# Gate logits from the cross output product and x1, and half of the rounding of the intermediates on ScalarE, in a one-core decoder layer

## The chip, the cores and the metric

The kernel runs on one core of one Trainium2 chip. The metric is the device time of one execution in microseconds (us), as the median of several runs. Engines are named as in the profile: PE is TensorE's matmuls and PEld its weight loads, DVE is VectorE, ACT is ScalarE, POOL is GpSimd, and SP is the engine that only issues DMAs here.

## The reference, cut to what matters

A post-norm decoder layer over 8 sequences of 112 tokens with 256 features, float32: causal self-attention with an ALiBi term, cross attention to a context of 375 rows per sequence, then a mixture of 8 experts (256 to 1024 to 256) of which each token takes the one with the largest gate logit.

```
x1 = layernorm(x + attention(x))
p  = softmax((x1 Wq^T + bq) (ctx Wk^T)^T / 16)
x2 = layernorm(x1 + (p (ctx Wv^T + bv)) Wo^T + bo)
top = argmax(x2 gate_w^T + gate_b + expert_bias)
out = layernorm(x2 + relu(x2 w1[top] + b1[top]) w2[top] + b2[top])
```

## The kernel before

The program is written by hand for each engine: each engine's list of instructions is in a fixed order, and engines wait for each other on named semaphores. It has three stages.

**First attention.** A loop n = 0 to 8; in turn n the scores of sequence n are made and the values of sequence n - 1 are finished. PE also does one piece of `prepare(n)` in each turn: products of weights that later stages use. `prepare(2)` makes c_x from raw Wk and bq (4 products with one moving column); `prepare(4)` transposes the gate weights into `gwT`; `prepare(5)` makes the bias `b_x` that is added to x1 (5 products, the last with a single row of ones as weights); `prepare(6)` and `prepare(7)` make `m_x`, the product of Wv and Wo, so that the cross output is one product. `prepare` is called in PE's turn after the next transposes and before the value products, so all that follows on PE comes after it.

**Second attention.** A loop n = 0 to 8, one sequence n per turn for the scores and k = n - 1 for the output. PE's order in a turn is: transposes of the probabilities (L1104), `query(n)`, the product of probabilities and context (`bank<-pcT,work`), `cross_scores(n)`, `gate(n - 3)` (`bank<-gwT,x2T`, 8 columns), the output product "out2" (`bank<-m_x,ccT`, 256 columns), `flip_x2(n - 2)` (L1033), `flip_x1(n + 1)` (L956), `flip_ctx(n + 1)` (L1025). VectorE's order is: reciprocal, `cross_max(n)` (L709), y2 = out2 times the reciprocal plus x1 and bias (L749), mean and variance (L655, L662), copy of the context (L704), one weight split (L682), x2 = (y2 - mean) rstd (L667), and 0 to 3 more weight splits. GpSimd makes rstd from the variance (L349, L351). ScalarE copies all that PE leaves in PSUM, `copy_x2T` among it.

**Weight splits.** Every expert weight is split into a float16 high part (ScalarE, L456, 128x1024) and a bfloat16 rest (VectorE, L682). There are 32 quarters. Lists of counts say how many each engine does at each place of each turn: `HIGH_FIRST`, `HIGH_MIDDLE`, `HIGH_LATE` for ScalarE, `LOW_FIRST`, `LOW_EARLY`, `LOW_LATE` for VectorE. Those that are left are done in the tiles.

**Routing and tiles.** After the second attention PE still does `gate(6)`, `flip_x2(7)` and `gate(7)`. VectorE adds the gate bias to all logits at once (L787), takes the maximum (L789) and works out a table of rows (to L874); the GpSimd gathers rows of x2 for 11 tiles (8 of 128 rows, 3 of 64). In each tile PE multiplies by w1 (three products for each pair of split operands, L1182 to L1184), ScalarE applies bias and relu (L590) into four quarters of `hid`, VectorE rounds each quarter to float16 (L889) and takes the bfloat16 rest (L891), and PE multiplies the tile before by w2 (L1199 to L1203). `rows_hi` (ScalarE) and `rows_lo` (VectorE, L882) split the gathered rows of the next tile, which `first_product` of it waits for. The splits of the last four weight quarters stand in tiles 0 to 3 of VectorE's list.

Of the kernel before, what the change touches and what calls it, by code (L numbers as in the profile page):

```python
# [32 lines left out]
P = 128  # L33
# [5 lines left out]
def decoder_layer(nc, x, ctx_in, w_qk, w_v, slope, wk, w_xv, bv, wq, bq, wo, bo,  # L39
# [24 lines left out]
    with ExitStack() as stack:  # L64
# [29 lines left out]
        m_x = sb("m_x", [P, DC, D])  # L94
# [3 lines left out]
        gb = sb("gb", [S, E])  # L98

# [9 lines left out]
        bv_col = sb("bv_col", [P, DC])  # L109
        bv_wide = sb("bv_wide", [P, DC, S])  # L110
# [10 lines left out]
        x1T = sb("x1T", [P, DC, S])  # L121
        ccT = sb("ccT", [P, DC, S])
        x2T = sb("x2T", [P, DC, S])
# [66 lines left out]
        def cols2(b, n=S):  # L190
# [14 lines left out]
            x2T_psum x2T_ready gate_psum logit_ready  # L205
# [38 lines left out]
        HIGH_MIDDLE = [0, 1, 1, 1, 1, 1, 1, 1, 0]  # L244
# [3 lines left out]
        LOW_LATE = [3, 1, 2, 1, 2, 1, 2, 1, 0]  # L248

        GATE = 512 - B * E  # L250


        def height(i):

            return P if i < E else HALF

# [82 lines left out]
        def _(pool):  # L339
# [43 lines left out]
            load("bias_in", bv_col[:, :], bv.rearrange("(c p) -> p c", p=P))  # L383
            load("bias_in", bo_row[:, :], bo.rearrange("(o d) -> o d", o=1))
# [69 lines left out]
        def _(act):  # L454
# [23 lines left out]
            def prepare(n):  # L478
# [17 lines left out]
                if n == 5:  # L496
                    act.wait_ge(s["bx_psum"], 1)
                    copy(b_x[:, :], bank[7][0:S, 0:D]).then_inc(s["bx_ready"], 1)
                if n == 7:
                    act.wait_ge(s["m_psum"], 1)  # L500
                    copy(m_x[:, :, :], bank[6][:, :].rearrange("p (c d) -> p c d", c=DC)).then_inc(s["m_ready"], 1)
# [5 lines left out]
            def copy_x1T(k):  # L507
                act.wait_ge(s["x1T_psum"], k + 1)
                copy(x1T[:, :, :], cols2(1)).then_inc(s["x1T_ready"], 1)
# [4 lines left out]

            def copy_x2T(k):
                act.wait_ge(s["x2T_psum"], k + 1)
                copy(x2T[:, :, :], bank[1][:, 256:256 + DC * S].rearrange("p (c n) -> p c n", c=DC)).then_inc(s["x2T_ready"], 1)
# [34 lines left out]
            for n in range(B + 1):  # L552
# [17 lines left out]
                if n >= 2:  # L570
                    copy_x2T(n - 2)
                split_hi(HIGH_LATE[n])
            copy_x2T(B - 1)
# [8 lines left out]
            def relu_half(i, e, h):  # L582

                act.wait_ge(s[f"h{h}_psum"], i + 1)
                for k in range(FC // 2):
# [5 lines left out]
                    if k % 2 == 1:  # L591
                        last.then_inc(s[f"h{c // 2}_ready"], 1)

# [6 lines left out]
            for i in range(ALWAYS):  # L600
# [5 lines left out]
                if i == 1:  # L606
# [11 lines left out]
        def _(dve):  # L618
# [66 lines left out]
            def prepare(n):  # L685
                if n == 1:
                    dve.wait_ge(s["bias_in"], 16 * 2)
# [49 lines left out]
            for n in range(B + 1):  # L737
# [7 lines left out]
                if n >= 1:  # L745
# [6 lines left out]
                    ln_merge(2, S, n - 1)  # L752
                if n + 1 < B:
# [3 lines left out]
                if n >= 1:  # L757
                    if n >= 3:
                        dve.wait_ge(s[f"x2_stored{(n - 1) % 2}"], 16 * ((n - 1) // 2))
                        dve.wait_ge(s["x2T_psum"], n - 2)  # L760
# [17 lines left out]
            def need(n):  # L778
# [6 lines left out]
            dve.wait_ge(s["gate_psum"], B)  # L785
            dve.wait_ge(s["gb_ready"], 1)
            need(do(dve.tensor_tensor(logit[:, :, :], bank[0][0:S, GATE:512].rearrange("p (b e) -> p b e", e=E),  # L787
                                      rows(gb[:, :], B), ALU.add)))
# [95 lines left out]
            def split_hidden(i, q):  # L884
                def part(v):
                    return v[:, q * QF:(q + 1) * QF].rearrange("p (c n) -> p c n", n=P)[:, :, 0:height(i)]
# [4 lines left out]
                dve.tensor_tensor(part(hid_lo[i % 2]), part(hid), part(hid_hi[i % 2]), ALU.subtract).then_inc(s[f"lo{q}_ready"], 1)  # L891
# [23 lines left out]
            for i in range(ALWAYS):  # L915
# [10 lines left out]
                if i < 4:  # L926
# [15 lines left out]
        def _(pe):  # L942
# [24 lines left out]
            def prepare(n):  # L967
# [29 lines left out]
                if n == 5:  # L997
                    pe.wait_ge(s["gwT_ready"], 1)
                    pe.wait_ge(s["wide_ready"], 1)
                    pe.wait_ge(s["bias_in"], 16 * 2)  # L1000
                    for e in range(DC):
                        mm(bank[7][0:S, 0:D], bv_wide[:, e, :], woT[:, e, :], e, DC)
                    mm(bank[7][0:S, 0:D], ones[0:1, 0:S], bo_row[:, :], DC, DC).then_inc(s["bx_psum"], 1)
                if n in (6, 7):
                    if n == 6:
                        pe.wait_ge(s["a_ready"], 1)
# [21 lines left out]
            def flip_x2(k):  # L1028
                pe.wait_ge(s["x2_ready"], k + 1)
                if k:  # L1030
# [226 lines left out]
```

## Time and profile before

| | |
|---|---|
| median of 3 runs | 188.32 us (187.74 to 188.55) |
| the profiled execution's own time | 186.29 us |
| its span in the trace | 184.6 us |
| mean granted TensorE clock, share of full speed | 0.948 |
| busy: PE / DVE / ACT / POOL | 84% / 69% / 53% / 38% |
| first attention, second attention, routing, tiles and end (starts) | about 5 / 46 / 101 / 116 us |

The page of the profile gives busy time by engine, the groups of instructions by line, and a chain of work that ended last. The trace can be asked for any stretch in order of time. "Idle before" is the time in which an engine did nothing ahead of an instruction, with what released it. Durations of neighbouring instructions on one engine overlap in the pipeline, so the cost of an instruction in a stream is the distance between starts, not its duration. A float32 matmul is two records on PE and a transpose is one.

### The profile page before, as it was taken

How to read it: one execution, taken by the hardware profiler on the slowest of the kernel's cores; microseconds unless marked ns; L12 is line 12 of the kernel's file. 1: busy time of each engine (PE TensorE's matmuls, PEld its weight loads, DVE VectorE, ACT ScalarE, POOL GpSimd, SP SyncE). 2: the span in 40 equal slices, each digit the busy share in tenths (PEclk: the TensorE clock that was granted, in tenths of full speed). 3: DMA queues.
4: the chain of work that ended last, by engine and by line, in shares of the span. 5: the costliest groups of instructions: out<-in, count | busy, mean ns of one | idle time of the engine just before them, and what ended most of it. 6: DMA issues, size and time to landing. Idle time of an engine off the chain costs nothing. (4 is left out here: it accounts for less than half of the span.)

```text
span 184.6 us, 4115 instructions
## 1 busy us (share of the span) xinstructions
PE 154.9 (84%) x1474; PEld 136.7 (74%) x1474; DVE 126.9 (69%) x345; ACT 97.1 (53%) x260; POOL 70.5 (38%) x112
## 2 busy tenths in 40 slices
PE   6699979998799899898884418689999999999920
PEld 6588857886788698696672318689999999899920
DVE  0205786676998977866966397399988887877730
ACT  2256656577778977975940600865445534344300
POOL 4292133343513351352031007711564554344352
PEclk9999999999999999999998556999999999999985
DMA  4999999389459697599610001320213961000000
GB/s 135 307 299 327 374 261 224 122 275 381 160 141 267 192 261 248 175 279 313 246 45 28 25 0 30 90 56 4 57 29 143 379 246 54 32 5 21 14 18 17
DMA packets 17258, 28.98 MB, mean 157 GB/s; under 512 B 1696, under 2 KB 13240, under 8 KB 16849
## 3 DMA queue, kind: packets, MB, share of 16 engines
q1 hardware_dynamic: 15280, 25.88, 45.6%
q0 software_dynamic: 1280, 2.25, 4.3%
q10 hardware_dynamic: 672, 0.52, 1.0%
q8 instruction: 14, 0.23, 0.5%
q14 instruction: 12, 0.09, 0.1%
HBM read 23.66 MB, written 2.17 MB: 140 GB/s over the span
## 5 line engine op out<-in xcount | busy, mean ns | idle before, releaser
L682 DVE TENSOR_TENSOR w_all<-w_all 128x1024 bf16<-128x1024 f32 x32 | 39.1, 1238 | 0.0
L349 POOL TENSOR_TENSOR st<-st 112x1 f32<-112x1 f32 (+2 forms) x27 | 9.9, 368 | 69.6 <-DVE st L662 69.6
L590 ACT ACTIVATE work<-bank,b1T 128x128 f32<-128x128 f32 (+1 forms) x88 | 23.8, 358 | 24.1 <-PE bank L1184 24.1
L456 ACT ACTIVATE w_all<-w_all 128x1024 f16<-128x1024 f32 x32 | 33.3, 1054 | 0.3 <-DVE w_all L682 0.3
L1182 PE MATMUL bank<-work,w_all 128*128 128x128 f16 (+1 forms) x176 | 26.4, 212 | 2.1 <-DVE work L882 2.1
L456 ACT ACTIVATE work<-bank 128x224 f32<-128x224 f32 (+3 forms) x43 | 16.2, 378 | 22.2 <-PE bank L956 15.8
L1184 PE MATMUL bank<-work,w_all 128*128 128x128 f16 (+1 forms) x176 | 26.4, 212 | 0.0
L1183 PE MATMUL bank<-work,w_all 128*128 128x128 bf16 (+1 forms) x176 | 26.4, 212 | 0.0
L1199 PE MATMUL bank<-w_all,work 128*128 128x256 f16 (+1 forms) x88 | 24.1, 273 | 0.0
L1200 PE MATMUL bank<-w_all,work 128*128 128x256 f16 (+1 forms) x88 | 24.0, 273 | 0.0
L1201 PE MATMUL bank<-w_all,work 128*128 128x256 bf16 (+1 forms) x88 | 24.0, 273 | 0.0
L351 POOL TENSOR_TENSOR st<-st 112x1 f32<-112x1 f32 (+2 forms) x27 | 21.4, 794 | 2.1
L944 PE MATMUL bank<-work 128*112 128x112 f32 (+2 forms) x72 | 16.4, 352 | 4.2 <-DVE work L855 4.2
L1182 PEld LDWEIGHTS bank<-work,w_all 128*128 128x128 f16 x176 | 16.8, 98 | 3.1 <-DVE work L882 2.8
L891 DVE TENSOR_TENSOR work<-work 128x256 bf16<-128x256 f32 (+1 forms) x44 | 17.2, 390 | 1.5
L416 POOL DMA_INDIRECT work<-x_rows,row_in x11 | 12.6, 1144 | 13.1 <-DVE row_in L871 10.6
L1183 PEld LDWEIGHTS bank<-work,w_all 128*128 128x128 f16 x176 | 16.8, 98 | 0.1
L1184 PEld LDWEIGHTS bank<-work,w_all 128*128 128x128 bf16 x176 | 16.8, 98 | 0.0
L944 PE MATMUL bank<-pcT,work 125*128 125x112 f32 x96 | 12.6, 281 | 3.7 <-ACT pcT L456 3.7
L424 POOL DMA_INDIRECT out<-work,row_out x11 | 11.3, 1029 | 9.8 <-DVE work L667 8.3
L944 PEld LDWEIGHTS bank<-pcT,work 125*128 125x128 f32 x96 | 11.3, 191 | 4.8 <-ACT pcT L456 4.5
L889 DVE CAST work<-work 128x256 f16<-128x256 f32 (+1 forms) x44 | 11.9, 271 | 3.8 <-ACT work L590 3.6
(167 smaller groups left out, 316.7 us busy)
## 6 DMA issues: line engine op xcount, KB each, us to landing
w_all<-in_L_ffn_w SPq DMA_DIRECT2D x32, 512.0 KB, 10.4
w_all<-w_all SPq DMA_DIRECT2D x3, 1024.0 KB, 6.1
work<-in_ctx SPq DMA_DIRECT2D x8, 375.0 KB
x_rows<-x SPq DMA_DIRECT2D x8, 112.0 KB, 9.6
work<-in_x SPq DMA_DIRECT2D x1, 448.0 KB, 9.2
work<-in_x SPq DMA_DIRECT2D x1, 336.0 KB, 5.5
wqk_s<-in_L_attn_W_qk ACTq DMA_DIRECT2D x1, 256.0 KB, 3.7
w_all<-in_L_xattn_Wq SPq DMA_DIRECT2D x1, 256.0 KB, 6.1
```

The costliest lines, as they stand in the source:

```text
L351: pool.tensor_tensor(var, var, st[0:rows, 41:42], ALU.pow).then_inc(s[f"y{n}_rstd"], 1)
L456: return act.activation(dst, src, ACT.Copy, scale=scale)
L590: last = act.activation(hid[:, c * P:c * P + height(i)], bank[h][:, k * P:k * P + height(i)], ACT.Relu, bias=bias)
L682: dve.tensor_tensor(low(i // 4, i % 4, 0, QW), raw(i, 0, QW), high(i // 4, i % 4, 0, QW), ALU.subtract).then_inc(s["lo_ready"], 1)
L891: dve.tensor_tensor(part(hid_lo[i % 2]), part(hid), part(hid_hi[i % 2]), ALU.subtract).then_inc(s[f"lo{q}_ready"], 1)
L944: return pe.matmul(dst, lhsT, rhs, start=(k == 0), stop=(k == last))
L1182: pe.matmul(dst, his[d], x_hi[:, d, :], start=(d == 0), stop=False)
L1183: pe.matmul(dst, his[d], x_lo[:, d, :], start=False, stop=False)
L1184: last = pe.matmul(dst, los[d], x_hi[:, d, :], start=False, stop=(d == DC - 1))
L1199: pe.matmul(dst, hi, high(e, q, at, D), start=(c == 0), stop=False)
L1200: pe.matmul(dst, lo, high(e, q, at, D), start=False, stop=False)
L1201: pe.matmul(dst, hi, low(e, q, at, D), start=False, stop=False)
```

## The change

The logits of a token are a linear function of x2, and x2 is y2 minus its mean, times rstd. So x2 gate_w^T is rstd times (y2 gate_w^T minus mean times the row sums of gate_w), and y2 gate_w^T is made of the cross output product with 8 more columns (`m_x` times the gate weights, times the reciprocal), a product of x1 with the gate weights, and a constant row. The change makes these in the second attention:

- `m_x` has 264 columns instead of 256; out2 is followed in the same PSUM bank by one product with a row of ones (`b_gate`) and two products of x1T with `gwT`. x1T has two buffers.
- VectorE makes each sequence's logits with three small operations of 112x8 elements: two after the variance, one ahead of x2. The addition over all logits ahead of the maximum is gone. PE's out2 waits for the second of them (`raw_ready`) instead of y2.
- `flip_x2`, `gate` and `copy_x2T` are gone, with what stood of them behind the loop.
- `prepare(5)` has six more products on PE (two for the row sums, four for Wo times gate), and ScalarE two more copies; `prepare(6)` has four products for the 8 columns of `m_x` and four with one column of weights for the constant row, and ScalarE two more copies. One more small load (`bo_col`) on GpSimd's queue.
- In the tiles ScalarE rounds the second and the fourth quarter of `hid` behind its own relu, and VectorE rounds only the first and the third; VectorE still takes all four rests.
- One high split and one low split move from turn 7 of the second attention to the tiles (ScalarE tile 2, VectorE tile 4).

```
-        HIGH_MIDDLE = [0, 1, 1, 1, 1, 1, 1, 1, 0]
+        HIGH_MIDDLE = [0, 1, 1, 1, 1, 1, 1, 0, 0]
-        LOW_LATE = [3, 1, 2, 1, 2, 1, 2, 1, 0]
+        LOW_LATE = [3, 1, 2, 1, 2, 1, 2, 0, 0]
...
+            load("bias_in", bo_col[:, :], bo.rearrange("(c p) -> p c", p=P))
...
# ScalarE, prepare
-                    copy(b_x[:, :], bank[7][0:S, 0:D]).then_inc(s["bx_ready"], 1)
+                    copy(b_x[:, :], bank[7][0:S, 0:D])
+                    copy(gw_sum[:, :], bank[7][0:S, D:D + E], -1.0)
+                    copy(gw_out[:, :, :], bank[7][:, D + E:D + E + DC * E].rearrange("p (c d) -> p c d", c=DC)).then_inc(s["bx_ready"], 1)
+                if n == 6:
+                    act.wait_ge(s["gates_psum"], 1)
+                    copy(m_x[:, :, D:D + E], bank[7][:, 0:DC * E].rearrange("p (c d) -> p c d", c=DC))
+                    copy(b_gate[:, :], bank[7][0:1, DC * E:DC * E + E]).then_inc(s["gates_ready"], 1)
...
# ScalarE, relu_half
+                if i >= 2:
+                    act.wait_ge(s["y3_psum"], i - 1)
+                q = 2 * h + 1
+                act.wait_ge(s[f"h{q}_ready"], i + 1)
+                copy(quarter(hid_hi[i % 2], q, i), quarter(hid, q, i)).then_inc(s[f"hi{q}_ready"], 1)
...
# VectorE, second attention
                     ln_merge(2, S, n - 1)
+                    dve.wait_ge(s["y2_agg"], n)
+                    dve.scalar_tensor_tensor(part_logit[:, 0, :], gw_sum[:, :], st[0:S, 17:18], bank[5][0:S, D + E:D + 2 * E],
+                                             ALU.mult, ALU.add).then_inc(s["centred"], 1)
+                    dve.wait_ge(s["centred"], n)
+                    dve.scalar_tensor_tensor(part_logit[:, 1, :], bank[5][0:S, D:D + E], st[0:S, 5:6], part_logit[:, 0, :],
+                                             ALU.mult, ALU.add).then_inc(s["raw_ready"], 1)
...
+                    dve.wait_ge(s["raw_ready"], n)
+                    dve.wait_ge(s["y2_rstd"], n)
+                    dve.scalar_tensor_tensor(logit[:, n - 1, :], part_logit[:, 1, :], st[0:S, 18:19], gb[:, :],
+                                             ALU.mult, ALU.add).then_inc(s["logit_ready"], 1)
...
-                        dve.wait_ge(s["x2T_psum"], n - 2)
...
-            need(do(dve.tensor_tensor(logit[:, :, :], bank[0][0:S, GATE:512].rearrange("p (b e) -> p b e", e=E),
-                                      rows(gb[:, :], B), ALU.add)))
+            dve.wait_ge(s["logit_ready"], B)
...
# VectorE, tiles
-                dve.tensor_copy(part(hid_hi[i % 2]), part(hid)).then_inc(s[f"hi{q}_ready"], 1)
+                if q % 2 == 0:
+                    dve.tensor_copy(quarter(hid_hi[i % 2], q, i), quarter(hid, q, i)).then_inc(s[f"hi{q}_ready"], 1)
...
-                if i < 4:
+                if i < 5:
                     split_lo(1)
...
# PE, prepare(5) and prepare(6)
+                    for d in range(DC):
+                        mm(bank[7][0:S, D:D + E], ones[:, 0:S], gwT[:, d, :], d, DC - 1)
+                    for e in range(DC):
+                        for d in range(DC):
+                            last = mm(bank[7][:, D + E + e * E:D + E + (e + 1) * E], raw_wo[:, d, e * P:(e + 1) * P], gwT[:, d, :], d, DC - 1)
...
+                        pe.wait_ge(s["bx_ready"], 1)
+                        for c in range(DC):
+                            for e in range(DC):
+                                mm(bank[7][:, c * E:(c + 1) * E], raw_xv[:, e, c * P:(c + 1) * P], gw_out[:, e, :], e, DC - 1)
+                        for e in range(DC):
+                            mm(bank[7][0:1, DC * E:DC * E + E], bv_col[:, e:e + 1], gw_out[:, e, :], e, 2 * DC - 1)
+                        for e in range(DC):
+                            last = mm(bank[7][0:1, DC * E:DC * E + E], bo_col[:, e:e + 1], gwT[:, e, :], DC + e, 2 * DC - 1)
...
# PE, second_attention
-                if n >= 3:
-                    gate(n - 3)
...
-                    pe.wait_ge(s["y2_ready" if k else "y1_ready"], k if k else B)
+                    pe.wait_ge(s["raw_ready" if k else "y1_ready"], k if k else B)
                     for d in range(DC):
-                        last = mm(bank[5][0:S, 0:D], ccT[:, d, :], m_x[:, d, :], d, DC - 1)
+                        mm(bank[5][0:S, 0:D + E], ccT[:, d, :], m_x[:, d, :], d, DC - 1)
+                    mm(bank[5][0:S, D + E:D + 2 * E], ones[0:1, 0:S], b_gate[:, :], 0, DC)
+                    for d in range(DC):
+                        last = mm(bank[5][0:S, D + E:D + 2 * E], x1T[k % 2][:, d, :], gwT[:, d, :], d + 1, DC)
                     last.then_inc(s["out2_psum"], 1)
-                if n >= 2:
-                    flip_x2(n - 2)
...
# PE, behind the loop
-                gate(B - 2)
-                flip_x2(B - 1)
-                gate(B - 1)
```

## Rows read from the trace of the kernel before

**Rows 1.** Busy time of the engines, from the page.

```profile
PE 154.9 (84%) x1474; PEld 136.7 (74%) x1474; DVE 126.9 (69%) x345; ACT 97.1 (53%) x260; POOL 70.5 (38%) x112
```

**Rows 2.** Busy time in two turns of the second attention: start to end, length, engines.

```profile
59.55:66.79 7.24, 6.35 (x47) 5.42 (x46) 5.91 (x11) 5.77 (x12) 2.54 (x3) 1.00 0.71 227
66.79:73.09 6.30, 6.30 (x47) 5.42 (x46) 4.82 (x10) 4.94 (x11) 2.54 (x3) 1.00 0.88 235
```

**Rows 3.** The chain that ended last, end of attention to the maximum.

```profile
98.76 0.49 DVE y L749
...
101.07 0.42 DVE x L667
...
102.62 0.93 PE bank L944 x4
103.57 0.24 DVE logit L787
103.83 0.23 DVE work L789
```

**Rows 4.** PE in the first attention, timeline: start, duration, engine, line.

```profile
16.20 0.96 PE L944 MATMUL bank<-bq_col,w_all 128*128 128x1 f32 x8
17.02 0.68 PE L944 MATMUL bank<-pT,work 112*128 112x112 f32 x4
...
30.11 0.68 PE L944 MATMUL bank<-bo_row,ones 1*112 1x256 f32 x2
...
32.82 1.04 PE L944 MATMUL bank<-work,wqk_s 128*128 128x112 f32 x8
```

**Rows 5.** PE around the output product of turn 3, timeline.

```profile
64.51 0.46 PE L944 MATMUL bank<-gwT,x2T 128*112 128x8 f32 x4
64.83 1.10 PE L944 MATMUL bank<-m_x,ccT 128*112 128x256 f32 x4
65.76 0.36 PE L1033 MATMUL bank<-ident,x 112*128 112x112 f32 x2
65.96 0.35 PE L956 MATMUL bank<-ident,work 112*128 112x112 f32 x2
```

**Rows 6.** ScalarE and PE around the probabilities of turns 3 and 4, timeline.

```profile
60.12 0.35 ACT L456 ACTIVATE x2T<-bank 128x224 f32<-128x224 f32 x1
60.36 1.06 ACT L456 ACTIVATE w_all<-w_all 128x1024 f16<-128x1024 f32 x1
...
61.81 1.59 PE L944 MATMUL bank<-pcT,work 125*128 125x112 f32 x12 [0.89 <-ACT pcT L456]
...
67.61 0.46 ACT L456 ACTIVATE pcT<-bank 125x336 f32<-125x336 f32 x1
```

**Rows 7.** VectorE and PE, turns 3 and 4, timeline.

```profile
64.71 0.55 DVE L709 TENSOR_REDUCE st<-bank 112x1 f32<-112x375 f32 x1
...
66.79 0.48 PE L1104 MATMUL bank<-ident,pc 112*125 112x112 f32 x3
67.06 0.18 DVE L662 BATCH_NORM_AGGREGATE st<-st 112x2 f32<-112x6 f32 x1
...
69.35 0.41 DVE L667 TENSOR_SCALAR x<-y,st 112x256 f32<-112x256 f32 x1 [0.54 <-POOL st L351]
```

**Rows 8.** The last output product on PE and the split on VectorE beside it, timeline.

```profile
97.00 1.12 PE L944 MATMUL bank<-m_x,ccT 128*112 128x256 f32 x4
97.38 1.22 DVE L682 TENSOR_TENSOR w_all<-w_all 128x1024 bf16<-128x1024 f32 x1
```

**Rows 9.** Tiles: page group of the rounding; timeline of ScalarE and PE.

```profile
L889 DVE CAST work<-work 128x256 f16<-128x256 f32 (+1 forms) x44 | 11.9, 271 | 3.8 <-ACT work L590 3.6
...
119.53 0.38 ACT L456 ACTIVATE work<-bank 128x256 f16<-128x256 f32 x1 [0.42 <-PE bank L956]
120.43 0.23 PE L1182 MATMUL bank<-work,w_all 128*128 128x128 f16 x1 [0.94 <-DVE work L882]
143.33 0.23 PE L1182 MATMUL bank<-work,w_all 128*128 128x128 f16 x1 [0.19 <-DVE work L882]
```

More of the change, by code:

```diff
@@ L98, in decoder_layer @@
         gb = sb("gb", [S, E])
+        gw_out = sb("gw_out", [P, DC, E])
+        gw_sum = sb("gw_sum", [S, E])
+        b_gate = sb("b_gate", [1, E])
+        part_logit = sb("part_logit", [S, 2, E])
         spare = w_all[:, (4 * E + AHEAD - 3) * QW:].rearrange("p (n c d) -> p n c d", n=6, c=DC)
@@ L109, in decoder_layer @@
         bv_col = sb("bv_col", [P, DC])
+        bo_col = sb("bo_col", [P, DC])
         bv_wide = sb("bv_wide", [P, DC, S])
@@ L120, in decoder_layer @@
         x2 = [sb(f"x2_{u}", [S, D]) for u in range(2)]
-        x1T = sb("x1T", [P, DC, S])
+        x1T = [sb(f"x1T{u}", [P, DC, S]) for u in range(2)]
         ccT = sb("ccT", [P, DC, S])
-        x2T = sb("x2T", [P, DC, S])
         pc = sb("pc", [S, SK])
@@ L508, in copy_x1T @@
                 act.wait_ge(s["x1T_psum"], k + 1)
-                copy(x1T[:, :, :], cols2(1)).then_inc(s["x1T_ready"], 1)
+                copy(x1T[k % 2][:, :, :], cols2(1)).then_inc(s["x1T_ready"], 1)
             def copy_cT(k):
@@ L999, in prepare @@
                     pe.wait_ge(s["wide_ready"], 1)
-                    pe.wait_ge(s["bias_in"], 16 * 2)
+                    pe.wait_ge(s["bias_in"], 16 * 3)
                     for e in range(DC):
                         mm(bank[7][0:S, 0:D], bv_wide[:, e, :], woT[:, e, :], e, DC)
-                    mm(bank[7][0:S, 0:D], ones[0:1, 0:S], bo_row[:, :], DC, DC).then_inc(s["bx_psum"], 1)
+                    mm(bank[7][0:S, 0:D], ones[0:1, 0:S], bo_row[:, :], DC, DC)
+                    for d in range(DC):
[3 more added lines that the diff above has]
+                            last = mm(bank[7][:, D + E + e * E:D + E + (e + 1) * E], raw_wo[:, d, e * P:(e + 1) * P], gwT[:, d, :], d, DC - 1)
+                    last.then_inc(s["bx_psum"], 1)
                 if n in (6, 7):
                     if n == 6:
+                        pe.wait_ge(s["bx_ready"], 1)
[6 more added lines that the diff above has]
+                            last = mm(bank[7][0:1, DC * E:DC * E + E], bo_col[:, e:e + 1], gwT[:, e, :], DC + e, 2 * DC - 1)
+                        last.then_inc(s["gates_psum"], 1)
                         pe.wait_ge(s["a_ready"], 1)
@@ L1026, in flip_ctx @@
                 last.then_inc(s["cT_psum"], 1)
-            def flip_x2(k):
-                pe.wait_ge(s["x2_ready"], k + 1)
-                if k:
-                    pe.wait_ge(s["x2T_ready"], k)
-                for d in range(DC):
-                    last = pe.transpose(bank[1][:, 256 + d * S:256 + (d + 1) * S], x2[k % 2][:, d * P:(d + 1) * P], ident[0:S, 0:S])
-                last.then_inc(s["x2T_psum"], 1)
-            def gate(k):
-                pe.wait_ge(s["x2T_ready"], k + 1)
-                for d in range(DC):
-                    last = mm(bank[0][0:S, GATE + k * E:GATE + (k + 1) * E], x2T[:, d, :], gwT[:, d, :], d, DC - 1)
-                last.then_inc(s["gate_psum"], 1)
             def query(n):
                 pe.wait_ge(s["x1T_ready"], n + 1)
-                project(cols2(0), a_x, x1T).then_inc(s["rT_psum"], 1)
+                project(cols2(0), a_x, x1T[n % 2]).then_inc(s["rT_psum"], 1)
             def cross_scores(n):
```

29 lines of the change are left out of this document (11 added, 18 removed).

## The prediction

> **What bounds the kernel now.** I read the page first. PE is busy 84% of the span and no other engine comes near it [rows 1], but the three stages have different limits, so I then took the chain of work that ended last and the timeline of each stage. In the first attention PE goes from product to product: the values of one turn are followed at once by the projection of the next, at 32.82 us [rows 4]. What is put into `prepare` there is put into the path. In the second attention the turns are of two kinds [rows 2]. One of 6.30 us has PE busy for all of its 6.30, and is bounded by PE. One of 7.24 us has PE busy for 6.35: ahead of the product with the probabilities PE sits idle for 0.89 us until ScalarE has copied them [rows 6], and ScalarE is late because `copy_x2T` and a weight split stand ahead of that copy. These are turns 3, 5 and 7. At the end of the attention the chain goes y2, x2, transposes, copy, gate, logits, and the maximum starts at 103.83, which is 5.07 us after y2 at 98.76 [rows 3]. In the tiles PE is fed without a break from the second one on, but for one wait of 0.19 us for `rows_lo` at 143.33; the wait of 0.94 us at 120.43 in front of the second tile [rows 9] comes from the start-up of the pipeline.
>
> **1. First attention, added.** The nearest row to the new products is the product of raw Wk with one column: 4 products are 8 records, and from 16.20 to the next product at 17.02 they take 0.82 us, 0.1025 us a record [rows 4]. The other row is the old gate, 4 records from 64.51 to 64.83, 0.08 us each, where the first weight load was hidden behind a long product [rows 5]. `prepare(5)` has 6 new products, 12 records: 1.23 us. `prepare(6)` has 4 like them, 8 records: 0.82 us, and 4 more, 8 records, whose weights are a single column. No row shows such a load; I bound it by nothing and by 0.1025 us a record, and take 0.06, because weights of fewer columns should load faster: 0.48 us. The sum is 2.53 us, and with the gate's price per record and free one-column loads it is 20 x 0.08 = 1.6, with the full price for all 28 records 2.87. Nothing covers it, since PE sets the pace and all of both later stages starts behind it. The four small copies on ScalarE go between its copies while PE is in `prepare`; they are costed at nothing, and would cost some 0.2 us each if ScalarE were what PE waited for. PE's new wait for `bx_ready` in turn 6 looks back a whole turn. The additional load `bo_col` moves the small loads behind it on GpSimd's queue; their first reader is VectorE in turn 1, where its scores wait for PE anyway, so nothing.
>
> The Trainium skill, TensorE: Matmul & The Clock Gate, section "LDWEIGHTS (loading the stationary operand)", says that the time of a weight load goes by its columns and not by its rows. This speaks against the change at one place: the row of ones costs as much as a full weight load. It also would make the one-column loads all but free, and the sum in this part 2.1 us in place of 2.5. The trace agrees in so far as the product with a row of ones and the bias row, two records, is no cheaper than others of its width, 0.68 us in duration [rows 4]; on one column no row here says anything.
>
> **2. Second attention, PE.** The output product takes 65.76 - 64.83 = 0.93 us [rows 5]; 8 more columns on 256 are 0.03 us. Behind it come 3 products, 6 records: 0.48 by the gate's price, 0.62 by the other; I take 0.55. So each turn with an output product gains 0.58 us, and the seven turns 1 to 7 together 4.06. Removed are the two transposes of x2, 65.96 - 65.76 = 0.20 us in turns 2 to 7, together 1.20, and the gate, 0.32 us in turns 3 to 7, together 1.60 [rows 5]. Net +1.26 us. The early turns pay most, since they had neither of the two.
>
> **3. Second attention, ScalarE.** `copy_x2T` takes 60.36 - 60.12 = 0.24 us of ScalarE's time [rows 6]. In turns 3, 5 and 7 PE waits for what stands behind it, so 3 x 0.24 = 0.72 us come off. In turns 4 and 6 the copy of the probabilities starts at 67.61 [rows 6] and PE is nearly as late by itself; from nothing to 0.24 each, I take 0.1: 0.2 us. Together -0.92 us. Parts 2 and 3 give +0.34.
>
> **4. Second attention, VectorE.** Two small operations with a wait each stand between the variance at 67.06 and the copy of the context. The routing chain shows operations of this size at a distance of 0.26 us, from 103.57 to 103.83 [rows 3]; so 0.4 to 0.6 us for both and 0.1 to 0.26 for the third. Queued behind them are the context copy, a weight split and x2. But before x2 VectorE idles for 0.54 us to get rstd [rows 7], and that takes up most of it; 0.1 to 0.3 us are left, which delay `cross_max` in the turns where two splits leave VectorE no gap. There PE gets to the scores earlier by part 3 and the missing transposes, 0.44 us. `cross_max` starts at 64.71 and PE does not ask for its fruit until 66.79 [rows 7]; the maximum and the exponential need about 1.3 of these 2.08 us, so there are 0.8 of slack against a lateness of some 0.6. I cost it at nothing; if the cover is gone it is the rival below.
>
> **5. Turn 8.** The last output product starts at 97.00 and its records last 1.12, so y2 could start at 98.12, but a split that began at 97.38 [rows 8] holds VectorE and y2 starts at 98.76 [rows 3]. The moved split takes that away; the product is longer by 0.58, so y2 starts at 98.70 on the old clock: -0.06 us. Moving the split thus only pays for the longer product. The high split taken from turn 7 was in a gap of ScalarE: nothing.
>
> **6. Routing.** From y2 to the point at which rstd is there the old path takes 101.07 - 98.76 = 2.31 us [rows 3], and the two partial logits lie in the time in which VectorE waits for GpSimd. Then the logits (0.1), x2 (0.35) and the maximum: it starts 2.76 us after y2 instead of 5.07 [rows 3]. That is -2.31 us. All behind it (table, gather, warm-up products) moves as a block. The gather also waits for the last store of x2, which starts 0.1 later than before relative to y2; it has the whole routing to land.
>
> **7. Tiles.** VectorE loses two roundings per tile, each 0.27 us [rows 9], and can stay ahead of PE with a fifth split; the wait at 143.33 goes, 0.19 us [rows 9], up to 0.4 with what the pipeline loses around it; I take 0.2. In front of the second tile nothing is won: `rows_hi` starts at 119.53 when PE has delivered the transposes [rows 9], and the new rounding on ScalarE fits just ahead of it, from nothing to +0.3 us if it is late. Behind it in ScalarE's queue is the second half's relu, with slack in all later tiles. The later end of the low splits delays only the copies of spilled experts, needed in the ninth tile. In the other tiles PE does not wait, so VectorE's and ScalarE's loads are of no account.
>
> **Sum.** 2.53 + 1.26 - 0.92 - 0.06 - 2.31 - 0.20 = +0.30 us on the profiled execution's 186.29 us, so 186.6. The median of the runs was 188.32, 2.0 above that execution; the difference goes on it: 188.6 us. A measurement of this kernel tells about 0.5%, 0.94 us, from no change.
>
> **The rivals.**
> - **The small products are cheaper than the rows say (faster), chance 0.23.** 76 new records stand on PE's path (28 + 8 turns of 6), so all hangs on the price of one. If weight loads run ahead under other work and a record is 0.05 us, part 1 is 1.40, part 2 is 7 x 0.33 - 2.80 = -0.49, part 3 stays -0.92, part 5 is -0.31, and with -2.51 the sum is -2.83: 185.5 us. It becomes faster by over 0.5% when a record costs less than 0.075 us. Against it: the gate's 0.08 already has one of four loads hidden [rows 5].
> - **VectorE takes over the turns (slower), chance 0.17.** Place: turns 3, 5 and 7. It decides when the three small operations cost more than 0.8 us a turn. At 0.5 us each the addition is 1.5, less 0.54 of idle time is 0.96; with 0.44 from PE's side that is 1.40 against 0.8 of slack and 0.07 of longer PE work, 0.53 a turn, 1.6 in all: 190.2 us. For it: VectorE has no gap in front of `cross_max` in these turns [rows 7]. Against it: operations of this size are 0.26 apart [rows 3].
> - **Full price for every record, and the rounding on ScalarE late in the first tile (slower), chance 0.10.** 76 x 0.1025 gives +1.15 by the same sum, with 0.3 from part 7 +1.45: 189.8 us.
> - **The change does not shorten the routing, chance 0.03.** If the gather waited for the store of x2 and not for the table, parts 1 to 5 would stay at +2.8: 191.1 us.
>
> **Chances and range.** The forecast, losses and gains that cancel within 0.94 us, has 0.47. The range reaches down to the bounds of the prices: part 1 at 1.6, part 2 at 0.48 a turn, part 3 at -1.2, part 7 at -0.4 give -1.7 us, 186.6; and up to the rival of VectorE, 190.2. The likeliest case's own range is 187.4 to 189.6. Faster by over 0.5% 0.23, within 0.5% 0.47, slower 0.30.
>
> **What would show it.** Part 1: the distance between the projections of turns 5 and 6, and 6 and 7, grows by 1.2 and 1.3 us. Parts 2 and 3: turns 1 and 2 longer by 0.6 and 0.4, turns 3, 5 and 7 shorter by about 0.15, turns 4 and 6 the same. Part 4: VectorE's idle time before x2 near nothing, PE's transposes of the probabilities still following those of the context at once. Part 6: 2.8 us from the last y2 to the maximum. Part 7: no wait for `rows_lo` after the second tile. Wrong would be: records well under 0.08 us, a PE that waits for the exponential, or a second tile that starts later.

## The result, and the profile after

The changed kernel took 189.59 us at the median of 20 runs (187.34 to 193.89), the kernel before on the same chips 186.88 us (184.78 to 188.85). The ratio is 1.0134, with an interval of 1.0094 to 1.0174: slower by 2.5 us (1.8 to 3.3). Ratios are taken over the fast runs of each kernel alone, those within 1.5% of its fastest (11 of these 20), so they differ from the quotient of the medians, here 1.0145. The forecast was a rise of 0.3 us. The 188.32 us from which it started was the median of the first three of these runs of the kernel before, 1.4 us above the median of all 20, so the absolute time, 188.6 forecast, came nearer than the difference did. The profiled execution of the changed kernel took 189.24 us with a span of 187.5, against 186.29 and 184.6.

The page of the changed kernel: busy time, and the clock granted to TensorE in 40 slices, in tenths.

```profile
PE 160.4 (86%) x1502; PEld 140.6 (75%) x1502; DVE 125.5 (67%) x346; ACT 103.4 (55%) x278; POOL 67.5 (36%) x113
PEclk9999987999999999999999755899999999999996
```

PE is busy for 5.5 us more than before [rows 1], in 28 more records. To see where, I took the start of one fixed instruction of every stage from both timelines and subtracted. Two turns of the second attention of the changed kernel, and one stretch of its first attention (start to end, length, busy time by engine, granted clock, DMA share, GB/s):

```profile
65.17:72.44 7.27, 6.62 (x48) 5.41 (x46) 6.38 (x14) 5.64 (x11) 1.78 (x3) 1.00 0.73 210
72.44:78.81 6.37, 6.37 (x48) 5.33 (x47) 5.24 (x13) 4.58 (x10) 1.55 (x3) 1.00 0.95 248
27.00:28.00 1.00, 1.00 (x4) 0.72 (x4) 0.67 (x4) 0.26 (x2) 0.11 (x1) 0.50 1.06 245
```

These turns were 7.24 and 6.30 us [rows 2]: they have not become shorter, although `copy_x2T`, the transposes and the gate are gone. Over all stages, changed less before:

| stage | us |
|---|---|
| start, to the transposes of the value weights at 8.8 us | +0.13 |
| first attention, clock at half for about 3 us from 27 us on | +1.49 |
| `prepare(5)`, `prepare(6)` | +1.29, +1.26 |
| last turns of the first attention | -0.04 |
| turns 1 to 7 of the second attention | +0.84, +0.66, +0.03, +0.07, +0.01, -0.67, +0.23 |
| turn 8, transposes of the probabilities to y2 | +0.20 |
| last y2 to the maximum | -2.33 |
| the maximum to the start of the second tile | +0.14 |
| second tile to the end | -0.38 |
| sum | +2.9 |

The span grew by as much. Two of these entries are not the price of the change's instructions. The half clock (granted 0.50, the level of 1.2 GHz) in the first attention appears in the other profiled execution of the kernel before as well (last experiment). Turn 6 took 7.04 us in this execution of the kernel before, with a wait of 0.52 us for a context load, and 6.31 us in the other one. Without both the difference is 2.2 us in this pair of traces; in the second pair (first and last experiment), less the drops of the clock shown there, it is 1.7. So the change costs about 2 us, 1.1%.

The added work in `prepare`, PE's timeline (start, duration; a record is one pass of a product, two to each product here):

```profile
32.33 0.56 PE L960 MATMUL bank<-gwT,ones 128*112 128x8 f32 x4
32.74 1.04 PE L960 MATMUL bank<-gwT,w_all 128*128 128x8 f32 x8
33.64 0.68 PE L960 MATMUL bank<-pT,work 112*128 112x112 f32 x4
...
36.88 0.97 PE L960 MATMUL bank<-gw_out,w_all 128*128 128x8 f32 x8
37.78 0.24 PE L960 MATMUL bank<-gw_out,bv_col 128*1 128x8 f32 x4
37.88 0.24 PE L960 MATMUL bank<-gwT,bo_col 128*1 128x8 f32 x4
38.06 1.13 PE L960 MATMUL bank<-w_all 128*128 128x256 f32 x4
```

From start to start, the 12 new records of `prepare(5)` take 33.64 - 32.33 = 1.31 us, 0.11 each. In `prepare(6)` the eight with full weights take 0.90 us, 0.11 each, and the eight with a single column 38.06 - 37.78 = 0.28 us, 0.035 each.

The end of turn 3, where the forecast missed. First PE's products, then PE's weight loads of the same stretch:

```profile
69.89 1.05 PE L960 MATMUL bank<-m_x,ccT 128*112 128x264 f32 x4
70.87 0.36 PE L960 MATMUL bank<-b_gate,ones 1*112 1x8 f32 x2
71.16 0.56 PE L960 MATMUL bank<-gwT,x1T 128*112 128x8 f32 x4
71.57 0.39 PE L972 MATMUL bank<-ident,work 112*128 112x112 f32 x2
```

```profile
70.87 0.27 PEld L960 LDWEIGHTS bank<-b_gate,ones 1*112 1x112 f32 x2 [0.36 <-issue]
71.16 0.47 PEld L960 LDWEIGHTS bank<-gwT,x1T 128*112 128x112 f32 x4
71.47 0.27 PEld L972 LDWEIGHTS bank<-ident,work 112*128 112x128 f32 x2
```

The group now takes 71.57 - 69.89 = 1.68 us, where the output product alone took 0.93 [rows 5]: +0.75, not +0.58. The loads suggest why. The last one, with 112 rows behind a product of 128, begins 0.10 us ahead of its own product (71.47 against 71.57). Ahead of the row of ones the weight loads are idle for 0.36 us; its load begins at 70.87, the same instant as its product, and the next, at 71.16, begins with its product too. The wait is put down to issue, and the profile shows no semaphore behind it. The same idle time stands in front of the row of ones in all eight turns. It is idle time of the weight loads and only in part a price on PE; the price is what the experiment with full rows takes off, 0.27 us a turn.

The two ends of the chain that the change shortens, VectorE's timeline:

```profile
104.25 0.48 DVE L759 SCALAR_TENSOR_TENSOR y<-bank,st,x1b 112x256 f32<-112x256 f32 x1 [1.77 <-PE bank L960]
...
106.52 0.23 DVE L778 SCALAR_TENSOR_TENSOR logit<-part_logit,st,gb 112x8 f32<-112x8 f32 x1 [0.48 <-POOL st L356]
...
106.99 0.21 DVE L807 TENSOR_REDUCE work<-logit 112x8 f32<-112x64 f32 x1
```

The maximum starts 2.74 us after y2, before 5.07 [rows 3].

### The profile page after: what moved, and what is told of

Same layout as the page of the kernel before. It is cut to its first block and busy times, and to the rows that moved or that the text cites. A ratio compares the mean times of both kernels' runs of the same rounds, so it can differ in the third digit from the quotient of the medians.

```text
span 187.5 us, 4231 instructions
## 1 busy us (share of the span) xinstructions
PE 160.4 (86%) x1502; PEld 140.6 (75%) x1502; DVE 125.5 (67%) x346; ACT 103.4 (55%) x278; POOL 67.5 (36%) x113
## 5 line engine op out<-in xcount | busy, mean ns | idle before, releaser
L354 POOL TENSOR_TENSOR st<-st 112x1 f32<-112x1 f32 (+2 forms) x27 | 9.3, 344 | 73.5 <-DVE st L672 73.4
L907 DVE TENSOR_TENSOR work<-work 128x256 bf16<-128x256 f32 (+1 forms) x44 | 16.5, 387 | 2.5 <-ACT work L462 1.7
L356 POOL TENSOR_TENSOR st<-st 112x1 f32<-112x1 f32 (+2 forms) x27 | 16.3, 604 | 2.1
L430 POOL DMA_INDIRECT out<-work,row_out x11 | 12.1, 1098 | 10.2 <-DVE work L677 8.6
L960 PEld LDWEIGHTS bank<-work 128*112 128x112 f32 (+1 forms) x72 | 9.2, 171 | 6.7 <-DVE work L873 4.3
```

Source lines behind the costliest of these rows:

```text
L356: pool.tensor_tensor(var, var, st[0:rows, 41:42], ALU.pow).then_inc(s[f"y{n}_rstd"], 1)
L907: dve.tensor_tensor(quarter(hid_lo[i % 2], q, i), quarter(hid, q, i), quarter(hid_hi[i % 2], q, i), ALU.subtract).then_inc(s[f"lo{q}_ready ...
L960: return pe.matmul(dst, lhsT, rhs, start=(k == 0), stop=(k == last))
```

## The experiments

All were timed beside the kernel before, except the last, which is a single execution of it. "Ratio" is always to the kernel before.

**The changed kernel again.** Nothing is edited. The theory against it was that the change makes the clock fall in the first attention.

> The changed kernel once more, beside the kernel before on the same chip. In its first trace the granted clock was 0.50 from 27 to 30 us, in the middle of the first attention, which the trace of before does not have; that cost 1.5 of the 2.9 us between the two spans. Theory A (the drop is an accident of one execution, the products are the cost): no such drop in this trace, or one elsewhere, and a span about 1.4 us over that of before, a ratio near 1.008. Theory B (the change makes the clock fall there): the drop again in the same stretch and a ratio near 1.015.

Measured: 190.38 against 186.36 us, a quotient of 1.022, ratio 1.0101 (1.0033 to 1.0169), span 188.6. The first attention had no drop this time. The clock fell elsewhere:

```profile
98.00:100.00 2.00, 1.95 (x12) 1.73 (x12) 1.93 (x6) 0.00 (x0) 0.74 (x2) 0.77 0.00 0
100.00:102.00 2.00, 1.55 (x5) 1.06 (x4) 0.28 (x2) 1.92 (x3) 0.00 (x0) 0.50 0.19 57
120.00:122.00 2.00, 2.00 (x21) 2.00 (x20) 0.00 (x0) 0.92 (x3) 1.70 (x2) 0.50 0.45 131
```

The granted clock is 0.77 and then 0.50 at the end of the attention, where the last output product to y2 took 3.44 us instead of 1.96, and 0.50 in the first tile, so that the second followed after 5.64 us instead of 4.0. That the change is needed for a drop in the first attention is rejected: of the twelve profiled executions seven have one between 25 and 31 us, three of them among the six without the new products in `prepare`. Whether the change makes drops more frequent stays open: the median granted clock is 0.940 and 0.935 in the two measurements of the changed kernel, and 0.941 in the runs of the kernel before beside the second.

**The first attention's part alone.** The kernel before, with the products of `prepare(5)` and `prepare(6)`, their copies and the load of `bo_col`; their results are not used.

```
+ for d in range(DC): mm(bank[7][0:S, D:D + E], ones[:, 0:S], gwT[:, d, :], d, DC - 1)
...
+ for e in range(DC): last = mm(bank[7][0:1, DC * E:DC * E + E], bo_col[:, e:e + 1], gwT[:, e, :], DC + e, 2 * DC - 1)
+ last.then_inc(s["gates_psum"], 1)
```

> The kernel before with only the additional products and copies of prepare(5) and prepare(6), whose results nobody reads. Theory A (PE sets the pace of the first attention, every record is paid in full): +2.5 us, ratio 1.0135; the projections of turns 5 and 6 are 1.3 us further apart, those of turns 6 and 7 also 1.3. Theory C (later stages have slack that takes up a late start, for instance the wait for the context load in turn 6): +1.5 us or less at the end, though the first attention is 2.5 longer.

Measured: 188.67 against 186.36 us, ratio 1.0115 (1.0057 to 1.0173), so +2.1 us. From the transposes of turn 5 to those of turn 6 it takes 6.12 us, and 5.31 to those of turn 7, against 4.84 and 4.04: +1.28 and +1.27, the same as in the changed kernel. The turns of the second attention stay as before. By itself this part costs as much as nearly the whole change loses.

**The tiles' part alone.** The kernel before, with the rounding on ScalarE and the moved splits.

```
+ copy(quarter(hid_hi[i % 2], q, i), quarter(hid, q, i)).then_inc(s[f"hi{q}_ready"], 1)   # ScalarE, q = 1, 3
- if i < 4:
+ if i < 5:
      split_lo(1)
```

> The kernel before with only the rounding of the second and fourth quarter on ScalarE and the two weight splits moved from turn 7 to the tiles. From the trace of the changed kernel: the wait of 0.19 us for rows_lo in the sixth tile goes, and tiles to the end are 0.38 us shorter; and the last y2, which a weight split held for 0.6 us, starts that much earlier. Theory A: -0.9 us together, ratio 0.995. Theory D (the rounding on ScalarE delays the start of the second tile): the second tile starts 0.2 to 0.4 later after the first than the 4.01 us of before, and the ratio is 0.998 to 1.000.

Measured: 185.58 against 186.36 us, ratio 0.9969 (0.9938 to 1.0000). ScalarE's timeline in front of the second tile:

```profile
118.67 0.42 ACT L460 ACTIVATE work<-work 128x256 f16<-128x256 f32 x1
119.05 0.38 ACT L460 ACTIVATE work<-bank 128x256 f16<-128x256 f32 x1
```

The new rounding is 0.38 us ahead of the copy that the second tile waits for, and the second tile begins 4.06 us after the first, 4.01 before: the start-up pays 0.05. From the start of the fifth tile to that of the sixth it takes 5.64 us instead of 5.99, so -0.35, as the wait for `rows_lo` is gone. And without the longer product, the moved split does pay in turn 8:

```profile
98.32 0.48 DVE L758 SCALAR_TENSOR_TENSOR y<-bank,st,x1b 112x256 f32<-112x256 f32 x1 [0.66 <-PE bank L951]
```

VectorE now waits for PE and not PE for VectorE; y2 is 4.31 us after the transposes of the last probabilities instead of 4.92. In the changed kernel these 0.61 us are eaten by the longer product.

**Full rows for the row of ones.** The changed kernel; `b_gate` gets 128 rows, 127 of them zeros, and the product takes all rows of the matrix of ones. The sum is the same.

```
- b_gate = sb("b_gate", [1, E])
+ b_gate = sb("b_gate", [P, E])
+ pool.memset(b_gate[:, :], 0.0).then_inc(s["gate_zeroed"], 1)
- mm(bank[5][0:S, D + E:D + 2 * E], ones[0:1, 0:S], b_gate[:, :], 0, DC)
+ mm(bank[5][0:S, D + E:D + 2 * E], ones[:, 0:S], b_gate[:, :], 0, DC)
```

> The changed kernel with the constant row of the logits as 128 rows, of which 127 are zero, times 128 rows of ones, in place of one row times one row. The output stays the same. Theory E (a product with weights of a single row can not have them loaded while the product before it runs, nor let the next weights in): PE's idle time of 0.36 us on issue in front of these weight loads goes, and each of 8 turns is 0.2 us shorter on PE, ratio to before about 0.008 less than that of the changed kernel. Theory F (the small products cost this much whatever their rows): the turns stay at 1.68 us from the output product to the next transposes, and so does the ratio.

Measured: 186.46 against 186.36 us, ratio 1.0016 (0.9980 to 1.0052). PE's products and then its weight loads at the end of turn 2:

```profile
61.44 1.05 PE L962 MATMUL bank<-m_x,ccT 128*112 128x264 f32 x4
62.33 0.27 PE L962 MATMUL bank<-b_gate,ones 128*112 128x8 f32 x2
62.46 0.54 PE L962 MATMUL bank<-gwT,x1T 128*112 128x8 f32 x4
62.85 0.39 PE L974 MATMUL bank<-ident,work 112*128 112x112 f32 x2
```

```profile
62.11 0.40 PEld L962 LDWEIGHTS bank<-b_gate,ones 128*112 128x112 f32 x2
62.43 0.47 PEld L962 LDWEIGHTS bank<-gwT,x1T 128*112 128x112 f32 x4
```

The load starts 0.22 us ahead of its product and has no idle time. The group takes 62.85 - 61.44 = 1.41 us, 0.27 less. That is 0.93 + 0.48, or about 0.08 for each of six records, the gate's price. The turns are 6.87, 6.10, 6.99, 6.09, 7.00, 6.09 and 6.69 us, where the changed kernel has 7.14, 6.37, 7.27, 6.37, 7.26, 6.37 and 6.69, and turn 8 is shorter by 0.27 from the output product to y2. Seven times 0.27 is 1.9 us. On the same chip the ratio of the changed kernel was 1.0101, so the ratios differ by 0.0085, 1.6 us, though their intervals overlap; against the 1.0134 of its first measurement it is 2.2 us. The medians of the two kernels are 3.9 us apart. Their clocks differ too: the median granted clock is 0.935 in the changed kernel and 0.950 here. An estimate, the span times the share of the clock that is missing, averages 12.1 us a run there and 9.4 here, so up to 2.7 us of the gap may be the clock's. Whether the row of ones has a part in that is not shown. The only turn that did not get shorter is turn 7.

**Turn 7, a split moved back.** The kernel of the last experiment, with one low split of VectorE moved from the end of turn 6 to the end of turn 7.

```
- LOW_LATE = [3, 1, 2, 1, 2, 1, 2, 0, 0]
+ LOW_LATE = [3, 1, 2, 1, 2, 1, 1, 1, 0]
```

> The changed kernel with full rows, and one of VectorE's two weight splits behind x2 moved from turn 6 to turn 7. In the changed kernel turn 7 is 6.69 us whether its small products are slow or fast, and its maximum over the scores starts 1.97 us after the scores' first product where it was 1.46 before. Theory I (with the partial logits in its queue VectorE is late for the scores, and in turn 7, which has no transposes of a next sequence, PE has to wait for the exponential): turn 7 falls to 6.3 us or less, and the last y2 starts at most 0.2 later relative to its product, so 0.2 to 0.4 us less in all. Theory K (turn 7 is bounded by PE and ScalarE): it stays at 6.7.

Measured: 186.54 against 187.14 us, ratio 0.9983 (0.9936 to 1.0029), which can't be told from the kernel with the split in its old place. The timeline of VectorE and PE tells more:

```profile
94.13 1.43 PE L962 MATMUL bank<-work 128*112 128x375 f32 x4
95.59 0.55 DVE L721 TENSOR_REDUCE st<-bank 112x1 f32<-112x375 f32 x1 [0.56 <-PE bank L962]
96.89 0.58 PE L1123 MATMUL bank<-ident,pc 112*125 112x112 f32 x3
```

`cross_max` waits for PE here and starts 1.46 us after the scores' first product. In the changed kernel it stood behind two splits in this turn:

```profile
95.51 2.35 DVE L692 TENSOR_TENSOR w_all<-w_all 128x1024 bf16<-128x1024 f32 x2
97.86 0.53 DVE L719 TENSOR_REDUCE st<-bank 112x1 f32<-112x375 f32 x1
...
95.89 1.43 PE L960 MATMUL bank<-work 128*112 128x375 f32 x4
99.13 0.58 PE L1121 MATMUL bank<-ident,pc 112*125 112x112 f32 x3 [0.15 <-ACT pc L574]
```

There the maximum came 1.97 us after the scores' first product, and PE waited 0.15 us for the exponential. Without the second split turn 7 falls from 6.69 to 6.21 us. VectorE was the bound of this turn, and of this one alone, since full rows shortened all others by their 0.27 us. The two splits stand there in the kernel before too. What made VectorE late is mostly that the scores come sooner: their first product starts 4.14 us behind y2 in the changed kernel, and 4.52 us in the last experiment's trace of the kernel before. x2, with the splits behind it, starts 3.44 and 3.38 us behind y2, so the three small operations added only 0.06.

**The splits as before, in the changed kernel.** `HIGH_MIDDLE`, `LOW_LATE` and the two conditions in the tiles are those of the kernel before.

```
- LOW_LATE = [3, 1, 2, 1, 2, 1, 2, 0, 0]
+ LOW_LATE = [3, 1, 2, 1, 2, 1, 2, 1, 0]
```

> The changed kernel with the weight splits where they were before (seventh turn instead of the tiles). In the changed kernel the last output product with its three small ones ends 1.96 us after its start, where a split beside it would end too. Theory A (the move only pays where the product is short): the last y2 starts 0 to 0.2 us later than in the changed kernel and the ratio is within 0.001 of it. Theory H (the split in turn 7 holds the scores and the exponential as well): 0.5 us or more later.

Measured: 190.54 against 186.83 us, a quotient of 1.020, ratio 1.0091 (1.0034 to 1.0147). From the last output product to y2 it takes 100.58 to 102.54, 1.96 us, as in the changed kernel: with the long product the split has ended by the time that PE is done, and moving it wins nothing.

**The routing's gain without its price.** The kernel before; only the last sequence's logits are made from y2, transposed as x2 was; mean and rstd come in afterwards. Nothing is added to `prepare` or to turns 1 to 7.

```
+ for d in range(DC):   # y2 in place of x2
+     last = pe.transpose(bank[1][:, 256 + d * S:256 + (d + 1) * S], y2[:, d * P:(d + 1) * P], ident[0:S, 0:S])
...
+ dve.scalar_tensor_tensor(part_logit[:, :], gw_sum[:, :], st[0:S, 17:18], bank[5][0:S, D:D + E], ALU.mult, ALU.add)
+ dve.scalar_tensor_tensor(logit[:, B - 1, :], part_logit[:, :], st[0:S, 18:19], gb[:, :], ALU.mult, ALU.add)
```

> The kernel before with its old gate products for sequences 0 to 6 and another end for sequence 7 alone: PE transposes y2 instead of x2 while the variance is still being made, its gate product takes the columns of the final m_x's bank, and VectorE takes mean times row sums off and multiplies by rstd. The row sums are made in turn 8, where PE waits anyway; nothing is added to prepare and no turn 1 to 7 changes. Theory A (the routing start is what the change wins, its products are what it pays): y2 to the first rank product 4.1 to 4.4 us instead of 6.37, ratio about 0.989. Theory G (PE, cold and in order behind the last old gate, delivers the logits late): 5 us or more, ratio 0.993 or above.

Measured: 185.62 against 186.83 us, ratio 0.9883 (0.9803 to 0.9963). Its chain of waits, from the transposes of y2 on:

```profile
98.75 0.29 PE bank L1160 x2
99.06 0.37 ACT x2T L458
99.47 0.57 PE bank L959 x4
100.07 0.23 DVE part_logit L773
100.34 0.23 DVE logit L777
...
102.11 0.39 PE bank L1179 x7
```

y2 began at 98.07, so the first product of the ranks is 4.04 us behind it. It was 6.37 before and is 4.04 in the changed kernel as well: transposes, copy and gate fit into the time in which VectorE and GpSimd make mean and rstd. Its first tile ran mostly at a granted clock of 0.50, from 114 to 117 us, so that the second followed after 5.63 us; the gain of the span, 183.0 against 184.6, has this cost in it.

**With the tiles' part added.** The last kernel and the edit of the tiles' experiment.

> The edit of the last run together with the rounding on ScalarE and the moved splits. Theory A: the gains add, -2.1 from the routing, -0.6 from the last y2 and -0.3 in the tiles, ratio 0.984 to 0.986. Theory G: with y2 0.6 us earlier the old gate of sequence 6 is more in the way, and the sum falls short by that, ratio about 0.989.

Measured: 185.04 against 186.83 us, ratio 0.9898 (0.9823 to 0.9974), span 182.0. PE's timeline after y2, which starts at 98.46:

```profile
99.06 0.56 PE L966 MATMUL bank<-gwT,x2T 128*112 128x8 f32 x4 [0.45 <-ACT x2T L462]
99.48 0.39 PE L1167 MATMUL bank<-ident,y 112*128 112x112 f32 x2
```

y2 is 4.40 us after the transposes of the last probabilities instead of 4.88 in the last kernel, but its own transposes stand behind the old gate of sequence 6 and start 1.02 us after it instead of 0.54. The step from y2 to the ranks is 4.48 us instead of 4.04. So of the 0.48 us that the moved split wins, 0.44 are lost again, as theory G said, and what is left to gain is the tiles' 0.3 us. That doesn't show in the ratio beside intervals of 0.8%.

**And full rows for the bias.** `bo_row` of `prepare(5)`, which the kernel before has too, gets 128 rows. It is the last of three products there.

```
- bo_row = sb("bo_row", [1, D])
+ bo_row = sb("bo_row", [P, D])
- mm(bank[7][0:S, 0:D], ones[0:1, 0:S], bo_row[:, :], DC, DC)
+ mm(bank[7][0:S, 0:D], ones[:, 0:S], bo_row[:, :], DC, DC)
```

> The last kernel with the output bias in prepare(5) as 128 rows, of which 127 are zero, instead of one row. Theory E (one-row weights let no load run ahead on either side): the two idle times of 0.34 us on issue around this product in turn 5 go, -0.4 to -0.7 us against the last run. Theory F (the small products cost this whatever their rows): the same time as the last run.

Measured: 184.34 against 186.83 us, ratio 0.9868 (0.9804 to 0.9931), the lowest median of all kernels here. The weight loads around the bias in the kernel before, and then in this one:

```profile
30.11 0.27 PEld L944 LDWEIGHTS bank<-bo_row,ones 1*112 1x112 f32 x2 [0.34 <-issue]
30.72 0.52 PEld L944 LDWEIGHTS bank<-pT,work 112*128 112x128 f32 x4 [0.34 <-issue]
```

```profile
30.64 0.71 PEld L968 LDWEIGHTS bank<-w_all,bv_wide 128*112 128x112 f32 x4
31.38 0.39 PEld L968 LDWEIGHTS bank<-bo_row,ones 128*112 128x112 f32 x2
31.82 0.63 PEld L968 LDWEIGHTS bank<-pT,work 112*128 112x128 f32 x4
```

The idle times of 0.34 us are gone, and this turn takes 4.46 us instead of 4.84. The trace so shows the same for a second product of one row; the ratios of the last two kernels don't separate it. In this trace turn 6 took 7.24 us, with a wait of 0.71 us for a context load, and the gate of the last sequence ran at a lower clock, so that y2 to the ranks took 4.83.

**The kernel before again**, a single execution, for the clock.

> The kernel before once more, for its trace. Theory A: the 7.04 us of its turn 6, with a wait for a context load, were an accident of one execution, and the turn takes 6.3 us here. The granted clock may fall in the first attention or the first tile, as it did in traces of other kernels: then it belongs to no part of the change.

Measured: 186.81 us, span 185.1.

```profile
26.00:28.00 2.00, 2.00 (x10) 1.88 (x10) 0.95 (x5) 0.57 (x4) 0.79 (x2) 0.50 1.00 247
```

The clock is at half in the first attention here too, which cost 6.40 - 5.14 = 1.3 us between two projections, and turn 6 took 6.31 us. So neither the +1.49 us nor the -0.67 us of the table above needs the change. The long turn 6 stands in two of the seven traces whose second attention is the kernel before's up to turn 7 (7.04 and 7.24, the others 6.30 to 6.35), and in none of the five with the new products.

## Why the prediction was right in its range and wrong in its sum, step by step

The 189.59 us measured lie in the stated range of 186.6 to 190.2, but by luck: 1.4 us of them are the high median of three runs from which the forecast started. The range ends 1.9 us above that base, and the ratio gives a rise of 2.5. The likeliest case, no change beyond 0.94 us, did not come. The sum was +0.30 us, and the traces without the long turn 6 and the drops of the clock show about 2. The step that failed is the price of the small products in the second attention (part 2), with a smaller miss of VectorE in one turn (part 4).

- **Part 1, first attention**: +2.53 forecast, +2.55 measured, +2.1 by the ratio of the part alone. Two errors cancelled within it: records with full weights cost 0.11 and not 0.1025, those with one column 0.035 and not 0.06. What the Trainium skill says under TensorE: Matmul & The Clock Gate, section "LDWEIGHTS (loading the stationary operand)", that a load's time goes by its columns, agrees with the 0.035.
- **Part 2, PE in the second attention**: this is the term that was mis-sized. A turn gained 0.75 us and not 0.58, eight times 0.17, 1.4 us. I priced the row of ones like a record beside others. In the trace its load does not start under the product ahead, nor the next load under its own product; full rows take 0.27 us a turn off, after which the lower of my two prices, 0.08, holds. The trace of before had the sign: 0.34 us of issue in the weight loads on either side of the bias row, at which I had not looked, since I read the products' line alone. The Trainium skill's section on the weight load had me look at how long a load lasts, and there it agrees: the two loads of one row and 112 columns last 0.27 us, and so do the two of 112 rows and 128 columns at 71.47. What decides is when the load may start. The same page of the Trainium skill, section "The mechanism", lists that loads overlap running products only where the group of rows differs. The one row, which lies within the 128, agrees with that; loads of 128 rows under products of 128 rows do not, since they start 0.22 us ahead of their product, and there the measurement decides.
- **Part 3, ScalarE**: the direction held. PE's idle time before the product with the probabilities fell from 0.89 [rows 6] to 0.65 us, the 0.24 of `copy_x2T`.
- **Part 4, VectorE**: costed at nothing, which held in turns 1 to 6 as far as the traces tell: the three operations stand 0.26 us or less apart, and full rows shortened turns 3 and 5 by their whole 0.27. In turn 7 VectorE set the pace: moving the split took 0.48 us off in the kernel with full rows, of which 0.27 is what full rows had not been able to take off in this turn. That is the rival of VectorE in one turn out of three, but not by its mechanism: the scores came 0.38 us sooner after y2, and the small operations added 0.06. (By the rival's own sum it decides from 0.9 us on, not from 0.8.)
- **Parts 2 to 4 together**: +0.34 forecast for turns 1 to 7, +1.90 measured with 6.31 for turn 6 of before. Of the 1.56 missing, 7 x 0.17 = 1.19 is the row of ones. The remaining 0.37 is 0.24 in turn 7, 0.20 in turns 1 and 2, and -0.07 in the others. In turns 1 and 2 no gate stands ahead of the output product, and there it took 0.87 and 0.86 us before (52.14 to 53.01, 57.66 to 58.52), not the 0.93 of turn 3 that I used for all, so the gain was 0.81 and not 0.75.
- **Part 5, turn 8**: -0.06 forecast, +0.20 measured, of which 0.17 is the row of ones. The moved split did not pay for the longer product, as I had written: the longer product fits into the time that the split took anyway. Beside it the move is worth nothing (1.96 us to y2 with the move and without), and without it 0.61 us.
- **Part 6, routing**: -2.31 forecast, -2.33 measured, and -2.33 in the kernel that has this part alone.
- **Part 7, tiles**: -0.20 forecast, -0.38 from the second tile on and -0.35 at the sixth tile of the part alone; 0.05 was lost between the first tile and the second, and 0.09 ahead of the first.

With 0.75 a turn in part 2 the same working would have given +0.30 + 8 x 0.17 = +1.7 us, on the slow side of the bound of 0.94. The rival with the full price for every record had the right sign and the wrong cause: it raised all 76 records by a little, where 16 records of one row in eight turns carried 1.4 of the 1.7 us by which the sum fell short.

The weight of the trade is plain from the part-wise runs: the product moved out of the routing saves 2.3 us once, and its preparation alone costs 2.1 to 2.6, the eight turns 2 more. The version that makes only the last sequence's logits from y2 has the saving without either. The moved split adds next to nothing in it, as the old gate of sequence 6 then stands in the way.

## What to carry to other kernels

When a product is put on the path of a full PE, read the line of the weight loads around its nearest relative and not only that of the products: an idle time on issue there is a price that no duration shows. A bias or constant row added by a product with one row was better filled up with zeros to all 128 rows between tall products, by 0.27 us each time in one place and 0.38 in another. And when only the last of eight iterations has its result on the critical path, restructure that one, not the eight.

## What the runs showed of the hardware

- A weight load with one row between products of 128 rows began only with its own product, 0.36 us after the last load ended, eight times of eight (0.34 us at the bias row, and 0.70 us once at a granted clock of 0.50); with 128 rows it began 0.22 us ahead. The step from this product to the next is 0.29 us against 0.13.
- Products of 8 moving columns cost 0.11 us a record with 128 weight columns in `prepare`, 0.035 with one.
- The granted clock fell to 0.50 while PE was all but fully busy, in the first attention in seven of twelve traces (25 to 31 us; +1.3 and +1.5 us where it was measured), once at the end of the attention (+1.5 us) and in the first tile in two (+1.6 us), in kernels with the change and without it. What sets it off stays open. Drops of this size are larger than the gains of 0.3 us, which showed in the traces and not in the ratios.
